# Shared batches split five to three around the experts, with the experts' rows added in order of tokens

### Which function is being tuned?

```python
x = x + attention(layernorm(x))                 # x: 8 x 512 x 256, float32
x = x + ffn(layernorm(x))

def ffn(layer_input):                           # N = 4096 tokens, D = 256
    x = layer_input.reshape(-1, D)
    shared = silu(x @ shared_w_gate.T) * (x @ shared_w_up.T) @ shared_w_down.T
    shared = shared * sigmoid(x @ shared_gate_w.T)
    probs = softmax(x @ gate_w.T)               # 16 experts
    rw, sel = top_k(probs, 2)
    rw = rw / rw.sum(axis=-1, keepdims=True)
    combine = zeros((N, 16)).at[arange(N)[:, None], sel].set(rw)
    g, h = split(einsum('nd,edf->nef', x, w_gate_up), 2, axis=-1)
    expert_out = einsum('nef,efd,ne->nd', silu(g) * h, w_down, combine)
    return (expert_out + shared).reshape(B, S, D)
```

### What was edited?

Shared batches 0 to 4 run ahead of the experts and 5 to 7 behind them; four experts are loaded beside each of batches 1 to 4. Behind the experts rows are gathered and added in order of tokens. The sums of batches 0 to 6 all go through memory; they are loaded back into two buffers in turn, `y1` and a part of `stage`, and `TILES_BESIDE` lists how many tiles are added at each step of a batch. Only batch 7's rows are added to `x1` at the end.

```diff
-HALF = B // 2
-PER = E // HALF
-assert PER % 2 == 0 and PER == TB
-EXPERTS_FROM = [0, 0, 5, 10, 16]
+FIRST = 5
+PARITY = B // 2
+EXPERTS_FROM = [0, 0, 4, 8, 12, 16]
+TILES_BESIDE = {5: (0, 1, 1, 1, 1, 1, 3), 6: (1, 1, 1, 1, 1, 2, 3), 7: (1, 1, 1, 2, 2, 2, 1)}
+
+def tiles_beside(b, j):
+    counts = [n for batch in range(FIRST, B) for n in TILES_BESIDE[batch]]
+    first = sum(counts[:7 * (b - FIRST) + j])
+    return range(first, first + TILES_BESIDE[b][j])
...
+    sums_of = [y1[:, :, :], stage[:, :, :].rearrange("p two n -> p (two n)")[:, 0:TB * D].rearrange("p (t d) -> p t d", t=TB), x1]
...
-        for start, half in ((0, first_half), (HALF, second_half)):
+        for start, end, half in ((0, FIRST, first_half), (FIRST, B, second_half)):
...
     @block.sync
         def load_y1(b):
-            sp.dma_start(y1[:, :, :], item(y1_v, b)).then_inc(y1_in, 16)
+            sp.wait_ge(x1_left, 16 * (b + 1))
+            if b >= 2:
+                sp.wait_ge(result_out[b % 2], 16 * (b // 2))
+            sp.dma_start(sums_of[b % 2], item(y1_v, b)).then_inc(y1_in[b % 2], 16)
         def second_half(b, more):
             load_x1(b)
             load_next_xn(b, more)
-            sp.wait_ge(both_added, 2 * TB * (b - HALF) + TB)
-            sp.dma_start(item(out_v, b - HALF), y1[:, :, :]).then_inc(result_out, 16)
+            for j in range(FT + 1):
+                for m in tiles_beside(b, j):
+                    old, t = divmod(m, TB)
+                    if t == TB - 1:
+                        sp.wait_ge(both_added, m + 1)
+                        sp.dma_start(item(out_v, old), sums_of[old % 2]).then_inc(result_out[old % 2], 16)
+                        if old + 2 < B - 1:
+                            load_y1(old + 2)
             if more:
-                sp.wait_ge(result_out, 16 * (b - HALF + 1))
-                load_y1(b - HALF + 1)
-            sp.wait_ge(both_added, 2 * TB * (b - HALF + 1))
-            sp.dma_start(item(out_v, b), x1[:, :, :]).then_inc(x1_left, 16)
+                sp.wait_ge(y_done, TB * (b + 1))
+                sp.dma_start(item(y1_v, b), x1[:, :, :]).then_inc(x1_left, 16)
+            else:
+                sp.wait_ge(both_added, NT)
+                sp.dma_start(item(out_v, b), x1[:, :, :]).then_inc(x1_left, 16)
...
     @block.gpsimd
         for m in range(NT):
-            pair, r = divmod(m, 2 * TB)
-            n = pair * TB + r if r < TB else (pair + HALF) * TB + r - TB
             if m >= TB:
                 pool.wait_ge(both_added, m - TB + 1)
             for c in range(2):
                 pool.indirect_dma_start(out=back[:, m % TB, c, :], out_offset=None, in_=yg_rows,
-                                        in_offset=bass.IndirectOffsetOnAxis(ap=slots[:, c, n:n + 1], axis=0)).then_inc(gathered[m % TB], 16)
+                                        in_offset=bass.IndirectOffsetOnAxis(ap=slots[:, c, m:m + 1], axis=0)).then_inc(gathered[m % TB], 16)
...
     @block.vector
         def shared(b, more, beside):
...
             if more:
                 split_xT(b + 1)
+            beside(FT)
             dve.wait_ge(x1_in, 16 * (b + 1))
...
         def second_half(b, more):
+            def add_old(j):
+                for m in tiles_beside(b, j):
+                    old, t = divmod(m, TB)
+                    if t == 0:
+                        dve.wait_ge(y1_in[old % 2], 16 * (old // 2 + 1))
+                    add_first(m)
+                    add_second(m)
             shared(b, more, add_old)
-            dve.wait_ge(y_done, TB * (b + 1))
-            m = (b - HALF) * 2 * TB + TB
-            for t in range(TB):
-                add_first(m + t, t, b * TB + t, x1)
-            for t in range(TB):
-                add_second(m + t, t, b * TB + t, x1)
+            if not more:
+                dve.wait_ge(y_done, TB * B)
+                for m in range(NT - TB, NT):
+                    add_first(m)
+                for m in range(NT - TB, NT):
+                    add_second(m)
```

More of the change, by code:

```diff
@@ L829 @@
 SLOTS = MOE_TILES * P
-HALF = B // 2
-PER = E // HALF
-assert PER % 2 == 0 and PER == TB
-EXPERTS_FROM = [0, 0, 5, 10, 16]
+FIRST = 5
+PARITY = B // 2
+EXPERTS_FROM = [0, 0, 4, 8, 12, 16]
+TILES_BESIDE = {5: (0, 1, 1, 1, 1, 1, 3), 6: (1, 1, 1, 1, 1, 2, 3), 7: (1, 1, 1, 2, 2, 2, 1)}
+assert sum(sum(v) for v in TILES_BESIDE.values()) == NT - TB
+def tiles_beside(b, j):
+    counts = [n for batch in range(FIRST, B) for n in TILES_BESIDE[batch]]
+    first = sum(counts[:7 * (b - FIRST) + j])
+    return range(first, first + TILES_BESIDE[b][j])
 def ffn_views(stacks, projected, w_lo):
@@ L911, in build_ffn @@
     routing_steps, slots_ready, routed = sem("routing_steps"), sem("slots_ready"), sem("routed")
-    y1_in, first_added, both_added, result_out = sem("y1_in"), sem("first_added"), sem("both_added"), sem("result_out")
+    first_added, both_added = sem("first_added"), sem("both_added")
+    y1_in, result_out = ([sem(f"{name}{n}") for n in range(2)] for name in ("y1_in", "result_out"))
     rows = lambda d: d.rearrange("(b t p) d -> b p t d", p=P, t=TB)
@@ L930, in two_halves @@
             ahead(start)
-            for b in range(start, start + HALF):
-                half(b, b < start + HALF - 1)
+            for b in range(start, end):
+                half(b, b < end - 1)
     def fours_loop(engine, four_pairs):
@@ L1002, in tiles @@
             for par in range(2):
-                sp.wait_ge(scattered[par], SCATTERS * HALF)
+                sp.wait_ge(scattered[par], SCATTERS * PARITY)
             for n in range(FOUR):
@@ L1006, in tiles @@
             fours_loop(sp, four_pairs)
-            load_xn(HALF)
+            load_xn(FIRST)
             for n in range(FOUR):
@@ L1010, in tiles @@
             load_y1(0)
+            load_y1(1)
         def load_y1(b):
-            sp.dma_start(y1[:, :, :], item(y1_v, b)).then_inc(y1_in, 16)
+            sp.wait_ge(x1_left, 16 * (b + 1))
+            if b >= 2:
+                sp.wait_ge(result_out[b % 2], 16 * (b // 2))
+            sp.dma_start(sums_of[b % 2], item(y1_v, b)).then_inc(y1_in[b % 2], 16)
         def second_half(b, more):
@@ L1028, in _ @@
         two_halves(lambda b: None, first_half, tiles, second_half)
-        sp.wait_ge(result_out, 16 * HALF)
+        for n in range(2):
+            sp.wait_ge(result_out[n], 16 * ((B - n) // 2))
         sp.wait_ge(x1_left, 16 * B)
@@ L1053, in _ @@
         for par in range(2):
-            pool.wait_ge(scattered[par], SCATTERS * HALF)
+            pool.wait_ge(scattered[par], SCATTERS * PARITY)
         for n in range(FOUR):
@@ L1142, in tiles @@
         def tiles():
-            act.wait_ge(x1_left, 16 * HALF)
+            act.wait_ge(x1_left, 16 * FIRST)
             for par in range(2):
@@ L1281, in shared, with add_rows, add_first, add_second @@
                                          scalar=gate[:, bass.ds(b * TB + t, 1)], in1=x1[:, t, :], op0=ALU.mult, op1=ALU.add).then_inc(y_done, 1)
[L1283 to L1293, removed]
+        def add_rows(c, m, done):
+            buffer = sums_of[m // TB % 2 if m // TB < B - 1 else 2]
+            dve.scalar_tensor_tensor(out=buffer[:, m % TB, :], in0=back[:, m % TB, c, :], scalar=weight[:, c, bass.ds(m, 1)],
+                                     in1=buffer[:, m % TB, :], op0=ALU.mult, op1=ALU.add).then_inc(done, 1)
+        def add_first(m):
+            dve.wait_ge(gathered[m % TB], 32 * (m // TB + 1))
+            add_rows(0, m, first_added)
+        def add_second(m):
             dve.wait_ge(first_added, m + 1)
-            add_rows(1, t, n, buffer, both_added)
+            add_rows(1, m, both_added)
         def first_half(b, more):
@@ L1344, in second_half @@
         def second_half(b, more):
[L1345 to L1353, removed]
-            shared(b, more, add_old)
-            dve.wait_ge(y_done, TB * (b + 1))
-            m = (b - HALF) * 2 * TB + TB
-            for t in range(TB):
-                add_first(m + t, t, b * TB + t, x1)
-            for t in range(TB):
-                add_second(m + t, t, b * TB + t, x1)
+            def add_old(j):
[5 more added lines that the diff above has]
+                    add_second(m)
+            shared(b, more, add_old)
+            if not more:
[4 more added lines that the diff above has]
+                    add_second(m)
         def start(b):
@@ L1487, in tiles @@
         def tiles():
-            pe.wait_ge(xT_split, HALF * DK)
+            pe.wait_ge(xT_split, FIRST * DK)
             for par in range(2):
                 transpose_x(par, par)
-            pe.wait_ge(h_done, HALF * FT)
-            pe.wait_ge(y_done, HALF * TB)
+            pe.wait_ge(h_done, FIRST * FT)
+            pe.wait_ge(y_done, FIRST * TB)
             pe.wait_ge(w_split, E)
```

### What does the profiler show before the change?

How to read it: one execution, slowest core, us unless ns; L and a number is a source line. 1 busy time by engine, 2 the same in 40 slices (tenths; PEclk the granted TensorE clock), 3 DMA queues, 4 the chain that set the end, 5 groups by cost and what they waited for, 6 DMA issues and landing times. The chain is left out here.

```text
span 909.9 us, 16352 instructions
## 1 busy us (share of the span) xinstructions
PE 768.8 (84%) x5617; PEld 583.3 (64%) x5619; DVE 523.9 (58%) x1158; ACT 401.8 (44%) x777; POOL 360.3 (40%) x658
## 2 busy tenths in 40 slices
PE   2587999999999999998775967994799999699894
PEld 2354575666657566665435856883699999588784
DVE  6375686776768677676514744443344444265563
ACT  3144565555655556464452313322255655232221
POOL 4214274462827446252732077274000000346652
PEclk9799999999999999999886987796799999799997
DMA  5677284656738374661204074674355554535452
GB/s 139 239 287 262 100 300 158 236 183 229 259 127 294 140 261 135 233 209 57 83 21 148 4 249 161 192 230 145 110 177 163 161 167 149 178 114 188 145 162 87
DMA packets 99316, 156.52 MB, mean 172 GB/s; under 512 B 7600, under 2 KB 75184, under 8 KB 95024
## 3 DMA queue, kind: packets, MB, share of 16 engines
q1 hardware_dynamic: 93104, 138.84, 45.5%
q0 software_dynamic: 6144, 16.79, 5.5%
HBM read 85.08 MB, written 70.25 MB: 171 GB/s over the span
## 5 line engine op out<-in xcount | busy, mean ns | idle before, releaser
L609 DVE TENSOR_REDUCE neg_max<-ps_w 128x1 f32<-128x512 f32 (+3 forms) x352 | 201.0, 633 | 68.5 <-PE ps_w L711 68.2
L546 ACT ACTIVATE probs<-ps_w 128x512 f32<-128x512 f32 x320 | 167.6, 612 | 33.9 <-PE ps_w L724 33.0
L1065 POOL DMA_INDIRECT srow<-yg_dram,slots x64 | 66.3, 1036 | 200.3 <-DMA yg_dram<-y 151.5
L408 POOL TENSOR_TENSOR pool_scratch<-minus_half 1x1 f32<-1x1 f32 x190 | 34.8, 183 | 260.7 <-ACT probs L546 221.9
L191 PE MATMUL ps_f<-stacks 128*128 128x512 f32 x176 | 77.3, 439 | 29.9 <-issue 13.4
L1082 ACT ACTIVATE silu<-ps_f 128x512 f32<-128x512 f32 (+1 forms) x48 | 28.6, 595 | 159.2 <-PE ps_f L193 101.8
L438 POOL TENSOR_SCALAR_AFFINE_SELECT probs<-probs 128x256 f32<-128x256 f32 (+1 forms) x224 | 93.7, 429 | 0.0
L1051 POOL DMA_INDIRECT xg_dram<-srow,slots x64 | 66.7, 1042 | 65.6 <-DVE slots L1218 27.5
L735 PE MATMUL ps_w<-probs,v_aug 128*32 128x512 f32 (+3 forms) x1024 | 81.6, 462 | 6.1 <-POOL probs L438 5.8
L192 PE MATMUL ps_f<-xT_lo_f,stacks 128*128 128x512 f32 x176 | 74.9, 426 | 0.0
L1263 DVE TENSOR_TENSOR h<-ps_f,silu 128x512 f32<-128x512 f32 (+1 forms) x48 | 33.1, 690 | 72.4 <-ACT silu L1082 45.5
(11 more groups left out here) (164 smaller groups left out, 1828.1 us busy)
## 6 DMA issues: line engine op xcount, KB each, us to landing
qk_dram<-projected SPq DMA_DIRECT2D x96, 256.0 KB, 4.3
stacks<-qk_dram SPq DMA_DIRECT2D x16, 1024.0 KB, 5.9
xg_dram<-zeros SPq DMA_DIRECT2D x20, 512.0 KB, 10.5
srow<-xg_dram SPq DMA_DIRECT2D x40, 256.0 KB, 2.8
q_st<-qk_dram SPq DMA_DIRECT2D x8, 1024.0 KB, 4.9
k_st<-qk_dram SPq DMA_DIRECT2D x8, 1024.0 KB, 8.4
projected<-experts SPq DMA_DIRECT2D x16, 384.0 KB
yg_dram<-projected SPq DMA_DIRECT2D x20, 256.0 KB, 2.2
```

The lines of the kernel that those rows point to most:

```text
L408: ticks = Ticks(pool, pool_ticks, lambda: pool.tensor_tensor(out=pool_scratch[:, 0:1], in0=minus_half[0:1, 0:1], in1=minus_half[0:1, 0:1], ...
L546: act.activation(probs[:, g, p * PAIR + half * BANK:p * PAIR + (half + 1) * BANK], ps_w[:, plan.bank(kind, which, half), :], ACT.Exp).then ...
L609: dve.tensor_reduce(out=neg_max[u][:, qt, first:first + len(heads)], in_=bank[:, 0:len(heads) * width].rearrange("p (h n) -> p h n", h=len ...
L1065: pool.indirect_dma_start(out=back[:, m % TB, c, :], out_offset=None, in_=yg_rows, in_offset=bass.IndirectOffsetOnAxis(ap=slots[:, c, n:n ...
```

### How fast was the old version?

| | us |
|---|---|
| median of 3 runs | 922.75 (918.79 to 922.98) |
| the profiled execution, its own time | 911.62 |
| its span in the trace | 909.9 |
| TensorE busy | 768.8 (84%) |
| VectorE busy | 523.9 (58%) |
| ScalarE busy | 401.8 (44%) |
| GpSimd busy | 360.3 (40%) |
| mean granted TensorE clock | 0.925 |

### Faster or slower?

Slower: a run takes 1.8% more time than it did.

| | before | after |
|---|---|---|
| median, us | 918.81 (908.9 to 922.98, 10 runs) | 930.79 (926.81 to 936.95, 10 runs) |
| ratio to before | | 1.018 (95% interval 1.0137 to 1.0223) |
| the profiled execution, its own time, us | 911.62 | 932.7 |
| its span in the trace, us | 909.9 | 931.0 |

The changed kernel is slower: by 1.3% in the medians, by 1.8% in the ratio. A ratio here compares the fast runs of both kernels alone, while a median takes all runs. The two profiled executions lie 21.1 us apart, more than the medians (12.0 us); what follows divides those 21.1 us.

What follows compares the result with a forecast made beforehand. TensorE was taken to set the end behind the experts. One batch gone (28.1 to 30.1 us) less one added (26.0 us), against a tail 2 to 3 us longer, was put at about minus 2 us: 920.5 us, range 909 to 933.

Steps and rivals of the forecast that it cites:

- The batch added ahead of the experts costs 26.0 us, as the undisturbed third one: Ahead of the experts: the added batch costs about 26.0 us, as rows are scattered by then and only four experts load.
- One batch of 28.1 to 30.1 us goes behind the experts, and three of some 29 us remain: Behind the experts: one middle batch of 28.1 to 30.1 us goes; three of some 29 us take about 88 us.
- GpSimd needs 2.5 us a tile, so the gathers end near 92 us, and the tail grows by 2 to 3 us: Behind the experts: 32 tiles gathered beside three batches end near 92 us against about 88 us; tail grows 2 to 3 us.
- Two to 4 us given back, less a longer tail, make about minus 2 us: Whole kernel: 2 to 4 us back from moving one batch, against a tail 2 to 3 us longer; net about minus 2 us.
- The additional loads of sums fall beside TensorE's work: Behind the experts: the three extra loads of sums fall beside TensorE's work.
- VectorE's additions fit in: Behind the experts: VectorE's extra additions, about 1.0 us a tile, fit into steps of 2.8 us, save in the last batch.
- Slower if the added batch is disturbed like the fourth: Ahead of the experts: added batch 16 us longer, like the fourth, gives about 935 us; slower overall had chance 0.28.

### Why was the prediction wrong?

The main cause of the measured slowdown: behind the experts the same 64 indirect gathers now run beside three shared batches instead of four, and while GpSimd gathers without a pause, TensorE's second product of the batch is held up. The batches there took 41.6, 36.8 and 38.5 us, 116.9 us together, where four batches had taken 121.8 us; 4.9 us came back instead of a batch's 28 to 30 us, and the batch moved ahead of the experts cost 25.8 us. With one gather per tile instead of two the kernel took 900.33 us, with the rows read by plain loads 903.05 us (by SyncE) and 896.11 us (by GpSimd), against 930.79 us. Beside the first three the kernel before had a median of 911.98 us, beside the changed kernel 918.81 us.

The measured 930.79 us lies inside the stated range of 909 to 933 us, but that is luck: the upper end stood for a disturbed batch ahead of the experts, and the loss came behind them.

- *The batch added ahead of the experts costs 26.0 us, as the undisturbed third one.* Right: the batches there end 25.8 us later. The fifth batch, with no scatter beside it, took 24.4 us; the other three shared their hold-ups differently (39.3, 39.2 and 36.4 us for 43.3, 27.1 and 43.1, result to result).
- *One batch of 28.1 to 30.1 us goes behind the experts, and three of some 29 us remain.* This is the step that failed. It took the remaining batches to be as long as before, with gathers beside them that cost GpSimd time and nothing else; they measured 41.6, 36.8 and 38.5 us, and 4.9 us came back. In the last batch the final matmul stands in the trace at 912.03 us, gathers run to 919.5 us, and TensorE's signal that the result is there comes only at 922.59 us.
- *GpSimd needs 2.5 us a tile, so the gathers end near 92 us, and the tail grows by 2 to 3 us.* The price of a tile was right (0.95 us and 0.30 us, twice). The last gather was issued 111 us after the first transpose (918.59 against 807.4), since the gathers wait for additions and the additions for a batch that is late. The tail did not grow, 6.67 us after 6.7; the loss lies inside the batches. Only with the sums' loads left out, where the last results came earlier, did the end wait for the gathers, 12.8 us.
- *Two to 4 us given back, less a longer tail, make about minus 2 us.* With the tail's 2 to 3 us these terms come to about half a microsecond gained; that slip is small beside the miss.
- *The additional loads of sums fall beside TensorE's work.* Right in the main: without any loads of sums after the first two the kernel took 927.59 us, still 1.0225 of before.
- *VectorE's additions fit in.* They do: with the same additions and fewer gathers two batches took 50.9 us, TensorE at full granted clock.
- *Slower if the added batch is disturbed like the fourth.* That sentence saw the right kind of loss in the wrong place. The wait of 12.24 us in the fourth batch, on something the trace didn't name, was carried only as a chance that the added batch is disturbed too. With the scatter of the changed kernel made plain stores, its three disturbed batches fell from 114.9 to 84.4 us: there it was the scatter's indirect transfers, likely before the change too, and behind the experts the gathers are of the same kind. Had that wait been traced to what GpSimd did beside it, the sum would have been another.

Before the change the gathers cost less for where they lay, as the timelines suggest. In the changed kernel each batch's results come 2 to 3 us after its last gather; before, this was so in two of four batches, with 4.5 and 6.4 us in the others. Before, eight tiles were gathered a batch, some 22 us, from 2 us into it, so the gathers' end fell near the end that TensorE's own work set. After, ten tiles take some 26 us and begin 6 to 8 us in, behind the first addition, so they end 32 to 34 us in, and the batch with them. That reading is drawn from the traces; no run moved the gathers alone. With the loads of sums left out, the last batch's results were in at 913.4 us while gathers ran on to 918.9 us, so the end of the gathers is not always what frees TensorE.

What inside the chip ties the gathers to TensorE stays open. It is not the bytes: with half of each row gathered the kernel took 935.91 us. It is not the use of GpSimd's queue alone: plain loads on it, each 541 ns instead of 997, left TensorE undisturbed. Whether the indirection or the lack of pauses does it, no run tells. That an engine waited for its own instructions to be loaded is not what the trace shows: the queues that load them moved nothing between 912.4 and 922.5 us.

### What carries over to other kernels?

A wait that the profile puts down to "remote" or "issue" is to be laid beside what the other queues did in the same microseconds before it is called noise; here the three waits of 8.78 to 10.20 us behind the experts lay over unbroken runs of indirect transfers. Packing such transfers beside fewer batches of matmuls can cost more than their issue time: compare a batch that has them with one that has none (36 to 39 us against 24.4 us here) before moving them. Where rows were moved in contiguous pieces, or gathered half as often, TensorE kept its pace here.

### What did the runs show of the hardware that was not expected?

Beside unbroken indirect gathers, each some 1.25 us, TensorE's matmuls came with gaps of 0.3 to 1.1 us, and their completion reached VectorE 7.3 to 10.6 us after the last of them stood in the trace. Half the bytes changed nothing (935.91 us), one gather per tile instead of two removed it (900.33 us).

The Trainium skill's page "SBUF — State Buffer", under "Who interferes with whom", says that "DMA never contends with a compute engine". These runs show a compute engine held up beside GpSimd's indirect transfers at 151 to 171 GB/s and not beside plain ones at 239 to 262 GB/s; the measurement decides. The runs don't show where the hold-up sits, so the rule about ports may stand, but it is no promise that TensorE keeps its pace.

A hold-up also cost clock. Between 912.4 and 922.5 us, with no matmul in the trace, the granted clock was 0.52, near the lower of its two levels (1.2 GHz). From the gaps of batch 6 on it was 0.50, from 875.2 to 888.8 us, and 1.00 from 888.9 to 899 us; matmuls of 128x512 took 0.63 us each at the end of the first stretch and 0.40 us in the second. Over batches 5 to 7 it was 0.81 to 0.83, against 1.00 in batches 6 and 7 with one gather per tile.
